# A tower of two transformer layers: the sparse attention's batch loop and the expert router as one loop

**Trace summary.** One profiled execution on the slowest core, in us unless ns is written; L12 is line 12 of the kernel. 1 busy time (PEld: TensorE's weight loads), 2 busy tenths in 40 slices (PEclk: granted clock), 3 DMA queues, 4 the chain that ended last, 5 costly groups with the idle time before them and its releaser, 6 DMA issues. The chain is left out here.

```text
span 1809.4 us, 27850 instructions
## 1 busy us (share of the span) xinstructions
PE 1185.1 (65%) x7341; PEld 665.8 (37%) x7384; DVE 1340.4 (74%) x2257; ACT 695.0 (38%) x1691; POOL 576.2 (32%) x824
## 2 busy tenths in 40 slices
PE   0005556477777699966888887489958887803760
PEld 0004444122222233323555553255534554802650
DVE  4798999688888799979899893698756666351442
ACT  0012233499999100010767677345423322200220
POOL 5342222532233000011666677355221110134006
PEclk9998777555555555559999999599989998556995
DMA  3435000111110111112222221410000000024975
GB/s 69 48 67 67 24 24 30 39 35 35 35 32 25 44 46 46 41 41 94 69 56 61 62 53 31 138 49 1 1 1 1 0 0 2 1 70 147 296 238 177
DMA packets 98378, 103.78 MB, mean 57 GB/s; under 512 B 13144, under 2 KB 94296, under 8 KB 98304
## 3 DMA queue, kind: packets, MB, share of 16 engines
q1 hardware_dynamic: 76240, 73.38, 14.9%
q0 software_dynamic: 4656, 12.72, 3.3%
q10 hardware_dynamic: 17408, 16.78, 2.8%
HBM read 68.10 MB, written 34.73 MB: 57 GB/s over the span
## 5 line engine op out<-in xcount | busy, mean ns | idle before, releaser
L887 DVE TENSOR_REDUCE neg_max<-PS 128x256 f32 (+3 forms) x512 | 385.9, 815 | 37.0 <-PE PS L808 34.9
L1333 DVE TENSOR_REDUCE m_q_max<-PS 128x4 f32<-128x512 f32 (+2 forms) x192 | 194.7, 1043 | 27.9 <-PE PS L1059 23.1
L920 ACT ACTIVATE PS<-PS,neg_max 128x384 f32<-128x384 f32 (+2 forms) x384 | 213.2, 559 | 3.2 <-DVE neg_max L887 0.6
L1304 ACT ACTIVATE m_probs<-PS 128x512 int8<-128x512 f32 (+1 forms) x352 | 175.1, 568 | 80.4 <-PE PS L1059 80.3
L1194 POOL CAST m_steps<-m_probs 128x2048 bf16<-128x2048 int8 (+3 forms) x128 | 165.7, 1322 | 117.2 <-ACT m_probs L1304 114.3
L804 PE MATMUL PS<-sa_qk 32*128 32x384 bf16 (+3 forms) x512 | 114.4, 443 | 71.6 <-ACT PS L920 63.0
L1052 PE MATMUL PS<-mq_other,mq_own 128*128 128x256 bf16 (+3 forms) x505 | 103.8, 308 | 51.2 <-DVE m_q_max L1333 39.9
L804 PE MATMUL PS<-sb_qk 32*128 32x256 bf16 (+3 forms) x512 | 114.1, 443 | 8.7 <-DMA sb_qk<-KT 6.2
L932 POOL TENSOR_TENSOR sa_narrow<-sa_narrow 128x256 f32<-128x256 f32 (+2 forms) x192 | 69.2, 360 | 149.7 <-ACT sa_narrow L914 120.3
L1052 PE MATMUL PS<-mk_other,mk_own 128*128 128x256 bf16 (+3 forms) x485 | 108.5, 298 | 10.8 <-ACT m_probs L1304 5.1
L808 PE MATMUL PS<-mask_k,ident 128*128 128x128 bf16 x512 | 101.2, 302 | 0.0
(11 more groups left out here) (437 smaller groups left out, 2663.5 us busy)
## 6 DMA issues: line engine op xcount, KB each, us to landing
e_w<-in_L_ffn_weights SPq DMA_DIRECT2D x64, 192.0 KB, 4.0
YS<-f_zero SPq DMA_DIRECT2D x16, 512.0 KB, 6.6
e_y<-YS ACTq DMA_DIRECT2D x32, 256.0 KB, 4.9
RS<-e_res ACTq DMA_DIRECT2D x32, 256.0 KB, 4.3
sa_qk<-QT SPq DMA_DIRECT2D x32, 128.0 KB, 2.0
sa_qk<-KT SPq DMA_DIRECT2D x32, 128.0 KB, 2.1
sb_qk<-QT SPq DMA_DIRECT2D x32, 128.0 KB, 2.1
sb_qk<-KT SPq DMA_DIRECT2D x32, 128.0 KB, 2.1
```

The costliest lines, as they stand in the source:

```text
L887: nc.vector.tensor_reduce(out[:, t, bass.ds(b * HG + hg, 1), h:h + 2].rearrange("p g h -> p (g h)"), g.PS[:, 2 * (u % SETS):2 * (u % SETS) ...
L920: last = nc.scalar.activation(bank, bank, ACT.Exp, bias=at(out), accum_out=at(sums))
L1304: nc.scalar.activation(key_tile(probs, h, t)[:, heads[0]:heads[-1] + 1], g.PS[:, WEIGHED + at % 3, 0:len(heads) * w].rearrange("p (n c) -> ...
L1333: v.tensor_reduce(out=q_max[:, half, t, hg * HG + heads[0]:hg * HG + heads[-1] + 1], in_=banks.rearrange("p b (n c) -> p b n c", c=w) if p ...
```

**Old kernel.**

| what | value |
|---|---|
| median of 3 executions | 1812.75 us (1805.1 to 1822.34) |
| the profiled execution: time, span | 1811.21 us, 1809.4 us |
| sparse attention, first normalise to last statistics | 1330.9 to 1530.9 us |
| the router's stage, first moment to last write of `chosen` | 1531.2 to 1591.5 us |
| the last reciprocal of the attention loop on VectorE | 1520.58 us |
| VectorE's first read of scores | 1343.44 us |
| VectorE, `t_scrap` STT: usual, beside GpSimd's bias add | 0.41 us, 2.57 us |
| GpSimd, H plus `bo_fold`, 128x1024 | 2.37 us, 8 times |
| VectorE, `t_sc` STT | 17.5 us in 32 |
| ScalarE, `r_yT` copy of 128x512 | 0.60 us |
| VectorE, multiplication of `r_logit` 128x1024 | 1.23 us |
| VectorE, write of `chosen` 128x1024 | 4.61 us |

**Task.**

```python
def _L1_attn_ref(summaries, Wq, bq, Wk, bk, Wv, bv, Wo, bo):     # K = 8
    q = summaries @ Wq + bq
    k = summaries @ Wk + bk
    v = summaries @ Wv + bv
    scores = jnp.einsum('bnd,bmd->bnm', q, k) / math.sqrt(d_)
    causal = jnp.triu(jnp.full((n_, n_), -jnp.inf, dtype=scores.dtype), k=1)
    scores = scores + causal
    topk_vals, topk_idx = jax.lax.top_k(scores, K)
    sparse = jnp.full_like(scores, -jnp.inf).at[bi, ri, topk_idx].set(topk_vals)
    attn = jax.nn.softmax(sparse, axis=-1)
    out = jnp.einsum('bnm,bmd->bnd', attn, v)
    return out @ Wo + bo

def _L1_ffn_ref(x, router_w, router_b, weights1, bias1, weights2, bias2):     # 32 experts
    logits = x_flat @ router_w.T + router_b
    routed_idx = jnp.argmax(logits, axis=-1)
    ...
    out_flat = y_all[routed_idx, jnp.arange(n)]

h = h + _L0_attn_ref(_layernorm(h, axis=-1), ...)
h = h + _L0_ffn_ref(_layernorm(h, axis=-1), ...)
h = h + _L1_attn_ref(_layernorm(h, axis=-1), ...)
h = h + _L1_ffn_ref(_layernorm(h, axis=-1), ...)
```

**Change tried.** Both stages become one loop in one block. The attention's buffers Y triple and the score buffers double; scores are copied from PSUM by ScalarE, with the shift as its bias; the causal mask is added by TensorE, as a matmul of the identity with the mask of the diagonal tile. VectorE's work on a row tile is split in two (`largest` and `kept`), with other work between. The bias add moves from GpSimd to VectorE, behind the normalising. GpSimd computes the router's moments batch by batch, by `first_scales`, which the kernel already uses elsewhere. VectorE then normalises straight into YA, and turning, logits and argmax follow one batch at a time, two and three steps behind. The loop is written out eight times instead of looping. Cut to its core:

```diff
-def sparse_attention(nc, g):
+def sparse_attention(nc, g, YA, chosen, router_wT, router_b):
...
-        mask = sb("mask", [P, S])
-        Y, yT, qT = sb("Y", [P, 2, TB, E]), sb("yT", [P, 2, EC, S]), sb("qT", [P, 2, EC, S])
-        scrap, shift = sb("scrap", [P, TB, E]), sb("shift", [P, 2, TB])
-        sc, left, ex, pr = sb("sc", [P, S]), sb("left", [P, S]), sb("ex", [P, 2, S]), sb("pr", [P, 2, S])
-        top, ntop, total, rec = sb("top", [P, TOPK]), sb("ntop", [P, 2]), sb("total", [P, TB]), sb("rec", [P, TB])
+        mask = sb("mask", [P, P])
+        Y, yT, qT = sb("Y", [P, 3, TB, E]), sb("yT", [P, 2, EC, S]), sb("qT", [P, 2, EC, S])
+        scrap, shift = sb("scrap", [P, TB, E]), sb("shift", [P, B, TB])
+        sc, left, ex, pr = sb("sc", [P, 2, S]), sb("left", [P, 2, S]), sb("ex", [P, 2, S]), sb("pr", [P, 2, S])
+        top, ntop, total, rec = sb("top", [P, 2, TOPK]), sb("ntop", [P, 2]), sb("total", [P, 2, TB]), sb("rec", [P, 2, TB])
         pT, avT = sb("pT", [P, TB, S]), sb("avT", [P, EC, S])
+        rw, rb = sb("rw", [P, EC, EXPERTS]), sb("rb", [P, EXPERTS])
+        number, left_over = sb("number", [P, EXPERTS], I32), sb("left_over", [P, EXPERTS])
+        rT, logit, best, first = sb("rT", [P, EC, S]), sb("logit", [P, TB, EXPERTS]), sb("best", [P, TB]), sb("first", [P, TB])
+        ln = sb("ln", [P, 5, 1, TB])
...
-            with pool.Fori(0, B) as b:
-                pool.wait_ge(normed, b * TB + TB)
-                h = g.H[:, bass.ds(b * TB, TB), :]
-                nc.gpsimd.tensor_tensor(h, h, g.bo_fold[:].unsqueeze(1).broadcast_to([P, TB, E]), ALU.add).then_inc(biased, 1)
...
+            norm_chain = Chain(pool, ln_chain)
+
+            def scales(b):
+                pool.wait_ge(counted, b * TB + TB)
+                first_scales(nc, pool, norm_chain, g, b, 1, 1, ln)
+                pool.sem_inc(r_scaled, 1)
+
+            for b in range(B):
+                scales(b)
...
+            def scores(b, t):
+                n, w = b * TB + t, (t + 1) * P
                 pe.wait_ge(q_ready, b * EC + EC)
+                if n > 1:
+                    pe.wait_ge(s_copied, n - 1)
+                out = g.PS[:, 2 + t % 2]
                 for d in range(EC):
+                    nc.tensor.matmul(out[:, 0:w], qT[:, b % 2, d, t * P:w], yT[:, b % 2, d, 0:w], start=(d == 0), stop=False)
+                if n == 0:
+                    pe.wait_ge(masked, 2)
+                nc.tensor.matmul(out[:, t * P:w], g.identf[:], mask[:], start=False, stop=True).then_inc(s_done, 1)
...
-            def step(b, half, ahead, behind):
-                turn_probs(b, 0)
-                scores(b, half, 2)
-                turn_probs(b, 1)
-                scores(b, half, 3)
-                if ahead:
-                    turn(b + 1, 1 - half)
-                    queries(b + 1, 1 - half)
-                turn_probs(b, 2)
-                if behind:
-                    projected(b - 1)
-                turn_probs(b, 3)
-                if ahead:
-                    scores(b + 1, 1 - half, 0)
-                    scores(b + 1, 1 - half, 1)
-                weighted(b, half)
+            for s in range(B):
+                if s > 0:
+                    weighted(s - 1, 0)
+                scores(s, 2)
+                if s > 0:
+                    weighted(s - 1, 1)
+                if s > 2:
+                    turn_routed(s - 3)
+                turn_probs(s, 0)
+                if s + 1 < B:
+                    turn(s + 1)
+                scores(s, 3)
+                if s > 2:
+                    logits(s - 3)
+                turn_probs(s, 1)
+                if s + 1 < B:
+                    queries(s + 1)
+                if s > 0:
+                    projected(s - 1)
+                turn_probs(s, 2)
+                if s + 1 < B:
+                    scores(s + 1, 0)
+                turn_probs(s, 3)
+                if s + 1 < B:
+                    scores(s + 1, 1)
+            for d in range(EC):
+                weighted(B - 1, d)
+            turn_routed(B - 3)
+            logits(B - 3)
             projected(B - 1)
+            turn_routed(B - 2)
+            logits(B - 2)
+            turn_routed(B - 1)
+            logits(B - 1)
 
...
+            def copy_scores(b, t):
+                n, w = b * TB + t, (t + 1) * P
+                act.wait_ge(s_done, n + 1)
+                act.wait_ge(shifted, b + 1)
+                if n > 1:
+                    act.wait_ge(exped, n - 1)
+                    act.wait_ge(replaced, n - 1)
+                nc.scalar.activation(sc[:, t % 2, 0:w], g.PS[:, 2 + t % 2, 0:w], ACT.Identity, bias=shift[:, b, t:t + 1]
+                                     ).then_inc(s_copied, 1)
...
+                dve.wait_ge(summed, b * TB + TB)
+                nc.vector.tensor_scalar(shift[:, b], shift[:, b], g.bk_fold[:, E:E + 1], None, ALU.add).then_inc(shifted, 1)
+                h = g.H[:, b * TB:(b + 1) * TB, :]
+                nc.vector.tensor_tensor(h, h, g.bo_fold[:].unsqueeze(1).broadcast_to([P, TB, E]), ALU.add).then_inc(biased, 1)
...
+            def largest(b, t):
+                n, w, half = b * TB + t, (t + 1) * P, t % 2
+                dve.wait_ge(s_copied, n + 1)
+                nc.vector.max(out=top[:, half], in_=sc[:, half, 0:w]).then_inc(topped, 1)
+                dve.wait_ge(topped, n + 1)
+                if n > 1:
+                    dve.wait_ge(exped, n - 1)
+                nc.vector.tensor_single_scalar(ntop[:, half:half + 1], top[:, half, 0:1], -1.0, ALU.mult).then_inc(top_ready, 1)
+                nc.vector.match_replace(out=left[:, half, 0:w], in_to_replace=top[:, half], in_values=sc[:, half, 0:w],
+                                        imm_value=GONE).then_inc(replaced, 1)
+
+            def kept(b, t):
+                n, w, half = b * TB + t, (t + 1) * P, t % 2
+                dve.wait_ge(exped, n + 1)
+                dve.wait_ge(replaced, n + 1)
+                if n > 1:
+                    dve.wait_ge(p_turned, n - 1)
+                nc.vector.scalar_tensor_tensor(out=pr[:, half, 0:w], in0=left[:, half, 0:w], scalar=GONE / 2,
+                                               in1=ex[:, half, 0:w], op0=ALU.is_lt, op1=ALU.mult,
+                                               accum_out=total[:, b % 2, t:t + 1]).then_inc(p_ready, 1)
...
+            def routed(b):
+                dve.wait_ge(r_scaled, b + 1)
+                for t in range(TB):
+                    n = b * TB + t
+                    normalise(nc, g, YA[:, n, :], n).then_inc(r_normed, 1)
+
+            picks = Steps(dve, picked)
+
+            def pick(b):
+                if b == 0:
+                    dve.wait_ge(w_in, 32)
+                    dve.wait_ge(numbered, 1)
+                    picks.link(nc.vector.tensor_copy(left_over[:], number[:]))
+                full = [P, TB, EXPERTS]
+                dve.wait_ge(l_done, b + 1)
+                nc.vector.tensor_tensor(logit[:], g.PS[:, 6, 0:TB * EXPERTS].rearrange("p (t x) -> p t x", t=TB),
+                                        rb[:].unsqueeze(1).broadcast_to(full), ALU.add).then_inc(l_read, 1)
+                dve.wait_ge(l_read, b + 1)
+                picks.link(nc.vector.tensor_reduce(best[:], logit[:], AX, ALU.max))
+                picks.link(nc.vector.tensor_tensor(logit[:], logit[:], best[:].unsqueeze(2).broadcast_to(full), ALU.is_ge))
+                picks.link(nc.vector.tensor_tensor(logit[:], logit[:], left_over[:].unsqueeze(1).broadcast_to(full), ALU.mult))
+                picks.link(nc.vector.tensor_reduce(first[:], logit[:], AX, ALU.max))
+                picks.link(nc.vector.tensor_tensor(chosen[:, :, b * TB:(b + 1) * TB].rearrange("p x t -> p t x"), logit[:],
+                                                   first[:].unsqueeze(2).broadcast_to(full), ALU.is_equal))
...
+            norms(0)
+            norms(1)
+            for s in range(B):
+                largest(s, 0)
+                largest(s, 1)
+                kept(s, 0)
+                largest(s, 2)
+                kept(s, 1)
+                if s + 2 < B:
+                    norms(s + 2)
+                largest(s, 3)
+                kept(s, 2)
+                if s > 2:
+                    pick(s - 3)
+                kept(s, 3)
+                inverse(s)
+                if s > 0:
+                    add(s - 1)
+                if s > 1:
+                    routed(s - 2)
+            pick(B - 3)
             add(B - 1)
+            routed(B - 2)
+            pick(B - 2)
+            routed(B - 1)
+            pick(B - 1)
...
-def choose_experts(nc, g, YA, chosen, router_wT, router_b):
...
-        choose_experts(nc, g, YA, chosen, router_wT, router_b)
+        sparse_attention(nc, g, YA, chosen, router_wT, router_b)
...
-        sparse_attention(nc, g)
```

More of the change, by code:

```diff
@@ L1910, in sparse_attention @@
[L1910 to L1913, removed]
-        block = c.enter_context(nc.Block())
-        FIRST, LINKS = 4, 2 * TB + 1
```

(211 more changed lines are left out.)

120 lines of the change are left out of this document (10 added, 110 removed).

**Effect.** New time over old: 0.9682, so faster.

The changed kernel takes 1755.91 us (median of 4 executions, 1750.95 to 1762.89) against 1814.64 us before: a ratio of 0.9682, with a 95% interval of 0.962 to 0.9744. That is 58.7 us less; the prediction had 1774 us with a range from 1761 us. The two profiled spans, 1809.4 and 1749.9 us, differ by 59.5 us.

| stretch, us | before | after |
|---|---|---|
| start of the stage to the first score matmul | 11.7 | 10.4 |
| first score matmul to the last batch's weighting | 178.0 | 157.4 |
| last weighting to the last write of `chosen` | 70.9 | 33.7 |
| one loop period, with routed work | no such period | 21.08 |
| one loop period, without routed work | 23.66 | 19.33 |

The account below looks back on a forecast made before the run. The prediction took TensorE to lead the attention loop, with VectorE below it. Of the router's 60.5 us it subtracted a 16 us tail, 3 us and 3 us: about 39 us saved, from 1812.75 to 1774 us, range 1761 to 1789 us.

Parts of the forecast that it names:

- The wait fills: Attention loop, TensorE before the query matmuls: the 4.09 us wait for the turned batch's copies should fill with other TensorE work.
- The period stays at about 24 us and the loop gets 3 us longer: Attention loop: 19.7 + 1.0 + 1.8 + 0.9, about 23.4 us a period, 24 us with small waits; 3 us more counted.
- The clock as the way to the slow side: Denser loop at clock 0.51: some 40 us a period, kernel about 1900 us; slower by over 1% had chance 0.03.
- The tail, forecast as some 16 us behind the last add and 3 us more ahead of it: Router work left after the loop: last batch's scales to argmax, some 16 us; batch 5's routed work before the last projection, 3 us.
- VectorE at some 17 us a period, below TensorE: VectorE in the loop: loses score read and bias-add block, gains bias add, normalising and argmax; some 17 us, below TensorE.
- The sum: Whole kernel: 60.5 - 16 - 3 - 3, about 39 us saved, from 1812.75 to 1774 us.

**Why the prediction was right in its direction and wrong in its size.**

**Main cause.** In the attention loop before the change, TensorE's query matmuls stood directly behind the turning of their batch, and ScalarE's copies of it stood behind an exponential that waited for VectorE. TensorE idled some 4.1 us in each period, and then ran the query matmuls at a mean granted clock of 0.53 in their first half and 0.82 in their second, in 5.40 us instead of 3.60 us. The new order has other TensorE work there: the idle is gone, the clock is 1.00, and the loop (first score matmul to last weighting) takes 157.4 us instead of 178.0 us although the router's matmuls are now in it; with the new loop but the router left in its old stage it takes 148.5 us. Exchanging only the exponential and the copies on ScalarE, in the kernel before, took 1783.8 us against 1814.2 us, with a loop of 151.9 us; putting the query matmuls back directly behind the turning, in the changed kernel, took 1792.3 us, with a loop of 189.6 us. The other part is the router's own stage: from the last weighting to the last choice the changed kernel takes 33.7 us instead of 70.9 us. So the reorder gives 29.5 us, and the router's move 28.3 us: 37.2 us less behind the loop, 8.9 us more in it.

**The wait fills: right.** The prediction said that the 4.1 us wait would be covered; in the changed kernel a period with routed work has TensorE busy for 21.08 of 21.08 us, and one without for 18.66 of 19.33 us.

**The period stays at about 24 us and the loop gets 3 us longer: wrong, and the step that failed.** The sum took TensorE's busy time of 19.7 us in a period as fixed work and added 3.7 us. The added work was sized well (0.87 + 1.71 + 4 x 0.22 = 3.46 us), but 1.8 us of the 19.7 us were the low clock's, whose mean of 0.93 stood in the row that the prediction used: 23.66 - 4.1 - 1.8 + 3.46 is 21.2 us, and 21.08 us was measured. It also charged routed work to every step, though only five of eight hold it; steps without it take 19.33 us in their steady form. The loop came out 20.6 us shorter, 23.6 us from the forecast. Filling the idle stretch of the kernel before with useless matmuls showed that the clock behind the idle was to blame for the 1.8 us: the query matmuls fell to 3.70 us at a clock of 1.00, the loop by 11.3 us, and the kernel to 1796.3 us against 1814.9 us.

**The clock as the way to the slow side: it came out the other way.** The prediction feared, with a small chance, that a denser loop might run at the router's 0.51. It ran at 0.99 over its whole length, against 0.93 before. In the loops compared here the clock fell only in or shortly behind an idle stretch of TensorE: behind those of 4.1 us the query matmuls started at 0.53. This agrees in direction with the Trainium skill, "TensorE: Matmul & The Clock Gate", section "HAM oscillation — how this bites in real kernels": idle gaps between bursts of matmuls put TensorE back to its half rate, and the next burst starts slow. But being busy did not bring the clock back everywhere. In the router's old stage TensorE idled 11.16 us and then had work without a break, all of it at the low clock:

```profile
1541.00:1581.00 40.00, 40.00 (x191) 39.62 (x190) 12.60 (x35) 9.56 (x16) 8.19 (x8) 0.50 0.00 1
```

The same turning and logits ran at 1.00 between the attention's matmuls. So the fear had a ground in the rows; why this stage stays low is not shown by these runs.

**The tail, forecast as some 16 us behind the last add and 3 us more ahead of it: too small.** Behind the last statistics it took 19.3 us, and ahead of them 4.1 us were added. The whole stretch from the last weighting shrank by 37.2 us, not by 41.5 us. VectorE's timeline in the changed kernel shows a step that the sum did not have, the logits of batch 6 ahead of the normalising of batch 7. The first two lines are batch 6, the last two batch 7:

```profile
1512.00 1.37 DVE L244 TENSOR_SCALAR YA<-H,mean,rstd 128x256 f32<-128x256 f32 x4
1518.98 0.29 DVE L2230 TENSOR_TENSOR t_logit<-PS,t_rb 128x128 f32<-128x128 f32 x1 [5.61 <-PE PS L2022]
...
1521.35 1.38 DVE L244 TENSOR_SCALAR YA<-H,mean,rstd 128x256 f32<-128x256 f32 x4
1529.10 0.29 DVE L2230 TENSOR_TENSOR t_logit<-PS,t_rb 128x128 f32<-128x128 f32 x1 [6.37 <-PE PS L2022]
```

GpSimd had the last batch's scales at 1518.5 us, but VectorE first waited for batch 6's logits, which took 3.62 us at a clock of 0.50, and took its argmax; only then, at 1521.35 us, did it normalise batch 7. That this order costs those 2.8 us is read from the trace and was not tried. The batch 7 logits, too, ran at 0.50 and took 3.62 us, the upper end of what the forecast allowed them.

**VectorE at some 17 us a period, below TensorE: right.** It is busy 17.05 us, with the bias add on it. With the bias add put back on GpSimd the changed kernel took 1760.9 us instead of 1755.9 us, with the loop 3.2 us longer; with the bias add alone moved to VectorE the kernel before took 1807.2 us instead of 1814.9 us. So its place is a small part of the gain. A scalar_tensor_tensor instruction (STT) of VectorE with two operands in SBUF takes 2.57 us beside GpSimd's bias add and 0.41 us else, which agrees with the Trainium skill, "SBUF — State Buffer", section "Who interferes with whom": such an instruction contends with a GpSimd instruction that reads SBUF.

**The sum.** The loop came out 23.6 us better than forecast, the tail 4.3 us worse, and the start, which the forecast left as it was, 1.4 us better: 20.7 us. The profiled spans differ by 59.5 us, the forecast was 38.7 us.

**What to carry to other kernels.**

When an engine idles in each period, its busy time is not the work that is left when the idle goes: read the granted clock in the windows right behind the wait, and price TensorE's work at the clock that it will have. Before reordering a loop, look for the instruction that heads the queue of the engine on which the bottleneck waits; here one exchange on ScalarE made the loop 26.1 us shorter, against 29.5 us by the whole reorder without the router. And a stage that runs at the low clock on its own can be cheaper inside a loop that runs at the high one: the router's turning and logits took TensorE 2.6 us a batch there, and 5.0 us a batch in a stage of their own.

**What the runs showed of the hardware that was not expected.**

- Four useless f32 matmuls of 128x512 in each of seven idle stretches made the kernel faster, 1796.3 us against 1814.9 us, and its loop 11.3 us shorter: the granted clock stayed at 1.00 through the loop.
- Behind the same idle stretch of 3.1 us, in one execution, the same query matmuls took 3.70, 5.40 and 6.66 us in different periods, at mean granted clocks of 1.00, 0.68 and 0.55. Other kernels show no clear limit either: behind an idle stretch of 2.69 us (the kernel before with the copies ahead of the exponential) the clock stayed at 1.00, and behind one of 1.34 us (the changed kernel with the query matmuls directly behind the turning) the projections took 5.62 us at 0.70 instead of 3.70 us at 1.00.
- In the router's stage of the kernel before, TensorE was busy for 40.00 us of 40.00 us at a granted clock of 0.50; the same instructions ran at 1.00 inside the changed kernel's loop.
- GpSimd's 22 short instructions a batch, busy 4.93 us in a period, left the VectorE instructions beside them at their usual length: the STT that writes `t_pr` from two operands in SBUF (128x128) took 0.28 to 0.30 us beside them and 0.28 us else, the normalising into YA 0.41 us either way.
